# The second stage in 155 tiles of 128 rows with both products in plain f32, and the norms' second halves a slot later

## The diff under test

SLOTS goes from 256 to 128, so the second stage has 155 tiles (16384 / 128 + 27) of 128 rows instead of 91. Its first product is one plain f32 product with W1 as it lies in the input, not three fp32r products; the split of W1 into two parts and its copy in DRAM are gone, and the biases stay in SBUF, where ACT finds them by a register. The rings become 16, 8 and 8 tiles. DVE's order of work in the second stage is interleaved anew. In the first stage, steps 6 and later of both norms (those that need ScalarE's first guess) move to the next tile's slot, statistics run 9 tiles ahead instead of 7, the routing groups are cut as 1, 1, 2 and seven of 4, and a group of 4 routes in thirds. The function that reads a tile's plan is the same.

```diff
 PAIRS = [(a, b) for a in range(E) for b in range(a + 1, E)]
 NP = len(PAIRS)
-SLOTS = 256
-SUB = SLOTS // P
+SLOTS = 128
 REGION = TOKENS + SLOTS
 
 PTILES = TOKENS // SLOTS + NP - 1
 WORDS = (PTILES + 3) // 4
-W1_ROW = 2 * H + HC
+
+COLS = (PTILES + P - 1) // P
 
 
 NORM_GROUPS = [1, 3] + 7 * [4]
-ROUTE_GROUPS = [1, 3] + 6 * [4] + [2, 1, 1]
+ROUTE_GROUPS = [1, 1, 2] + 7 * [4]
 SIZES = sorted(set(ROUTE_GROUPS))
 MOST = 4 * G
-STATS_AHEAD = 7
+STATS_AHEAD = 9
 CAST_AHEAD = 3
-W1_SPLIT = 4
 NORM_AHEAD = 3
-X_RING = 10
+X_RING = 12
 ADJ_RING = 10
-EARLY = 80
 
 LN1 = 10
 LN2 = 9
 DEG = 3
 ROUTE = 27
 
+SHARES = {1: [27], 2: [18, 27], 3: [9, 18, 27], 4: [9, 18, 27, 27]}
+
 
 SP_FILLS = 4
 ACT_FILLS = 12
 
 ROWS_AHEAD = 3
-ROWS_RING = 8
-W1_RING = 4
-OUT_RING = 4
+ROWS_RING = 16
+W1_RING = 8
+OUT_RING = 8
...
@@ -111,10 +111,10 @@
         n, i = ROUTE_GROUPS[own], k - ROUTE_FIRST[own]
     else:
         n, i = 1, 0
-    return j, 1 + ROUTE * i // n, 1 + ROUTE * (i + 1) // n
-
-
-def gnn_moe(nc, x, adj, w_msg, w_upd, gnn_bias, gate_w, gate_b, w1, b1, w2, b2, out, scratch, w1_dram):
+    return j, 1 + (SHARES[n][i - 1] if i else 0), 1 + SHARES[n][i]
+
+
...
@@ -385,26 +368,24 @@
...
-                load_adj(k)
-
-                if k == X_RING:
-                    sp.dma_start(w1_raw[:], w1.rearrange("e d h -> d e h")).then_inc(w1_in, 16)
+                load_adj(k - X_RING + ADJ_RING)
+
+                if k == X_RING + 4:
                     with nc.allow_non_contiguous_dma(reason="8 KB of biases, once"):
                         for c in range(HC):
-                            sp.dma_start(w1_block[:, :, 2 * H + c].bitcast(F32), b1[:, c * P:c * P + P].rearrange("e h -> h e"))\
-                              .then_inc(w1_in, 16)
-                if k == X_RING + W1_SPLIT + 2:
-                    sp.wait_ge(w1_lo_ready, 1)
-                    sp.dma_start(w1_dram.rearrange("e h c -> h e c"), w1_block[:].bitcast(F32)).then_inc(w1_stored, 16)
-                if k == X_RING + W1_SPLIT + 6:
+                            sp.dma_start(b1_cols[:].rearrange("h (e c) -> h e c", c=HC)[:, :, c],
+                                         b1[:, c * P:c * P + P].rearrange("e h -> h e")).then_inc(w1_in, 16)
                     for c in range(HC):
                         sp.dma_start(w2_all[:, c].rearrange("h (e d) -> h e d", d=P),
                                      w2[:, c * P:c * P + P].rearrange("e h d -> h e d")).then_inc(w2_in, 16)
                     sp.dma_start(b2_rows[:], b2.rearrange("e d -> (e d)").partition_broadcast(P)).then_inc(w2_in, 16)
+
+            for k in range(TILES - X_RING + ADJ_RING, TILES):
+                load_adj(k)
...
@@ -424,33 +405,30 @@
                 if t < NP:
                     sp.wait_ge(filled[t], 16)
                 wait(sp, result_ready, t - ROWS_RING + 1)
-                sp.dma_start(pay_c[:, t % ROWS_RING].rearrange("q s c -> q (s c)"),
-                             scratch[bass.ds(planned[t][0], SLOTS)].rearrange("(q s) c -> q (s c)", s=SUB))\
+                sp.dma_start(pay_c[:, t % ROWS_RING], scratch[bass.ds(planned[t][0], SLOTS)])\
                   .then_inc(rows_in[t % ROWS_RING], 16)
 
             def load_w1(t):
-                wait(sp, gel_ready, 2 * (t - W1_RING + 1))
+                wait(sp, hid_done, 2 * (t - W1_RING + 1))
                 for i in range(2):
-                    sp.dma_start(w1_s[:, t % W1_RING, i].bitcast(F32),
-                                 w1_dram[bass.ds(planned[t][1 + i] & 7, 1)].rearrange("o h c -> (o h) c"))\
+                    sp.dma_start(w1_s[:, t % W1_RING, i], w1[bass.ds(planned[t][1 + i] & 7, 1)].rearrange("o d h -> (o d) h"))\
                       .then_inc(w1_s_in[t % W1_RING], 16)
 
 
             sp.wait_ge(plan_ready, 1)
-            sp.wait_ge(w1_stored, 16)
-            for t in range(W1_RING):
+            for t in range(W1_RING // 2):
                 read_plan(t)
                 load_w1(t)
             sp.wait_ge(scattered, 16 * GRAPHS)
-            for t in range(W1_RING):
+            for t in range(W1_RING // 2):
                 load_rows(t)
-            for t in range(W1_RING, PTILES):
+            for t in range(W1_RING // 2, PTILES):
                 read_plan(t)
                 load_rows(t)
                 load_w1(t)
 
             for i in range(OUT_RING):
-                sp.wait_ge(out_stored[i], 32 * len(range(i, PTILES, OUT_RING)))
+                sp.wait_ge(out_stored[i], 16 * len(range(i, PTILES, OUT_RING)))
...
@@ -600,7 +565,7 @@
                 nc.scalar.activation(power2[:, 0:n], top2[:, 0:n], ACT.Exp).then_inc(powers_ready, 1)
 
             for k in range(-STATS_AHEAD, TILES + 1):
-                if inside(k + 2):
+                if inside(k + 2) and k + 2 > 0:
                     keep_xt1(k + 2)
                 if inside(k + 1):
                     keep_h(k + 1, 0)
@@ -612,18 +577,18 @@
                     take_powers(share[0])
                 if share and share[1] <= 9 < share[2]:
                     take_second_power(share[0])
-                if inside(k + NORM_AHEAD):
+                if inside(k + NORM_AHEAD) and k + NORM_AHEAD > 0:
                     normalise(k + NORM_AHEAD)
                 if inside(k + CAST_AHEAD):
                     cast_adj(k + CAST_AHEAD)
                 if ends(NORM_GROUPS, k + STATS_AHEAD) is not None:
                     first_guess(ends(NORM_GROUPS, k + STATS_AHEAD))
+                if k == -STATS_AHEAD:
+
+                    normalise(0)
+                    keep_xt1(0)
                 if ends(ROUTE_GROUPS, k) is not None:
                     second_guess(ends(ROUTE_GROUPS, k))
-                if k == W1_SPLIT:
-                    act.wait_ge(w1_in, 3 * 16)
-                    nc.scalar.activation(w1_block[:, :, 0:H], w1_raw[:], ACT.Copy).then_inc(w1_hi_ready, 1)
-
...
@@ -633,26 +598,32 @@
             for p in range(SP_FILLS, ACT_FILLS):
                 fill(act, at[p - SP_FILLS], p)
 
-            def round_xt(t):
+            def keep_xt(t):
                 act.wait_ge(xt_done, t + 1)
                 wait(act, hid_done, 2 * (t - 1))
-                nc.scalar.activation(xt_hi[:, t % 2], ps_xt[t % 2][:, 0:SLOTS], ACT.Copy).then_inc(xt_hi_ready, 1)
-
-            def gelu(t, i):
+                nc.scalar.activation(xt[:, t % 2], ps_xt[t % 2][:, 0:P], ACT.Copy).then_inc(xt_ready, 1)
+
+            def gelu(t, i, e):
                 act.wait_ge(hid_done, 2 * t + i + 1)
                 wait(act, y_done, t - 1)
-                bias = w1_s[:, t % W1_RING, i, 2 * H:].bitcast(F32)
                 for c in range(HC):
-                    last = nc.scalar.activation(gel[:, t % 2, HC * i + c], ps_hid[:, t % 2, i, c], ACT.Gelu,
-                                                bias=bias[:, c:c + 1])
+                    last = nc.scalar.activation(gel[:, t % 2, HC * i + c], ps_hid[t % 2][i][:, c], ACT.Gelu,
+                                                bias=b1_cols[:, bass.ds(e * HC + c, 1)])
                 last.then_inc(gel_ready, 1)
 
+            act.wait_ge(plan_ready, 6)
+            act.wait_ge(w1_in, 2 * 16)
+            word = None
             for t in range(-2, PTILES):
                 if 0 <= t + 2 < PTILES:
-                    round_xt(t + 2)
+                    keep_xt(t + 2)
                 if 0 <= t + 1 < PTILES:
-                    gelu(t + 1, 0)
-                    gelu(t + 1, 1)
+                    n = t + 1
+                    if n % 4 == 0:
+                        word = act.value_load(words[0:1, n // 4:n // 4 + 1])
+                    shift = 6 * (n % 4)
+                    gelu(n, 0, (word >> (shift + 3)) & 7)
+                    gelu(n, 1, (word >> shift) & 7)
...
@@ -926,31 +895,42 @@
                             route(routed, step)
                             step += 1
 
+
+                norm_dev, second_dev = ends(NORM_GROUPS, ahead - 1), ends(ROUTE_GROUPS, k - 1)
+
                 degrees(k, 1)
-                routes(1)
+                second_norm(second_dev, 6)
                 degrees(k, 2)
-                routes(1)
+                second_norm(second_dev, 7)
                 degrees(k, 3)
+                second_norm(second_dev, 8)
                 row_statistics(ahead, 0)
                 if inside(k):
                     mean_messages(k)
+                second_norm(second_dev, 9)
                 row_statistics(ahead, 1)
                 if inside(k):
                     graph_output(k)
+                first_norm(norm_dev, 6)
                 row_statistics(ahead, 2)
+                first_norm(norm_dev, 7)
                 routes(1)
+                first_norm(norm_dev, 8)
                 row_statistics(ahead, 3)
+                first_norm(norm_dev, 9)
+                routes(1)
+                first_norm(norm_dev, 10)
+                output_statistics(k, 0)
                 routes(1)
                 first_norm(norm, 1)
                 first_norm(norm, 2)
```

(203 more changed lines are left out.)

64 lines of the change are left out of this document (21 added, 43 removed).

## The computation

```python
def gnn(x, adj, W_msg, W_upd, bias):              # x: 128 x 128 x 128, adj: 128 x 128 x 128
    a = adj.astype(x.dtype)
    h = jnp.einsum('bnf,fu->bnu', x, W_msg)
    msg_sum = jnp.einsum('bij,biu->bju', a, h)
    deg = jnp.sum(a, axis=1)
    messages = jnp.where(deg[..., None] > 0, msg_sum / jnp.maximum(deg, 1.0)[..., None], 0.0)
    return jax.nn.relu(jnp.einsum('bnf,fu->bnu', x, W_upd) + messages + bias)

def ffn(x, gate_w, gate_b, W1, b1, W2, b2):       # 16384 tokens, D = 128, H = 256, 8 experts
    probs = jax.nn.softmax(xf @ gate_w + gate_b, axis=-1)
    top2_vals, top2_idx = jax.lax.top_k(probs, 2)
    cw = zeros((N, 8)).at[arange(N)[:, None], top2_idx].add(top2_vals)
    # sum over the experts: cw * (gelu(xf @ w1 + b1) @ w2 + b2)

x = x + gnn(layernorm(x), adj, ...)
x = x + ffn(layernorm(x), ...)
```

## Baseline

| what | value |
|---|---|
| time, median of 3 runs | 635.21 us (634.42 to 636.31) |
| the profiled execution, its own time | 636.12 us |
| its span in the profile | 634.5 us |
| busy share of the span: PE / DVE / ACT / POOL | 81% / 80% / 52% / 52% |
| granted TensorE clock, mean of the span | 0.901 |
| first stage, routing and scatter, until the first rows come back | about 0 to 299 us |
| second stage | about 299 to 634 us |

### Its profile

How to read it: one execution, slowest core, us unless ns; L and a number is a source line. 1 busy time by engine, 2 the same in 40 slices (tenths; PEclk the granted TensorE clock), 3 DMA queues, 4 the chain that set the end, 5 groups by cost and what they waited for, 6 DMA issues and landing times.

```text
span 634.5 us, 15571 instructions
## 1 busy us (share of the span) xinstructions
PE 514.4 (81%) x3806; PEld 480.1 (76%) x3806; DVE 506.4 (80%) x2139; ACT 331.2 (52%) x808; POOL 329.9 (52%) x375
## 2 busy tenths in 40 slices
PE   1786981878888787410999999999999999999992
PEld 0675871667676676300999999999999999999992
DVE  5497783777989878950799899999989999998993
ACT  2767661566767564100555555555555555555550
POOL 3002180454575747768356565656555655555554
PEclk9989876878979798555899999999999999999998
DMA  8742119643431101168777777777777778777730
GB/s 225 200 109 85 49 49 259 174 134 97 127 101 57 53 32 52 57 152 267 198 224 213 205 224 217 230 231 207 241 234 221 223 224 236 213 219 212 217 89 0
DMA packets 92711, 103.99 MB, mean 164 GB/s; under 512 B 14035, under 2 KB 63469, under 8 KB 92624
## 3 DMA queue, kind: packets, MB, share of 16 engines
q1 hardware_dynamic: 80208, 82.37, 45.7%
q0 software_dynamic: 10688, 19.33, 9.2%
q10 hardware_dynamic: 1728, 1.29, 0.9%
HBM read 79.90 MB, written 26.56 MB: 168 GB/s over the span
## 4 chain that ended last, share of the span: by engine, by line
DVE 45%; PE 18%; issue 15%; ACT 7%; POOL 5%; DVEq 4%; DMA 3%; POOLq 1%; ACTq 0%; SPq 0%
DVE xn L1068 8%; DVE with_low L1076 7%; DVE plus_low L1096 7%; DVE with_both L1081 7%; PE ps_h L1141 6%; DVE xt_lo L1060 4%; ACT xn L553 4%; POOL scratch L521 4%; PE ps_agg L1156 3%; DVE pre L739 2%; PE ps_gate L1165 2%; PE ps_t L1131 2%; PE ps_t L1148 2%; DVE result L1101 2%; DVEq L1081 2%
## 5 line engine op out<-in xcount | busy, mean ns | idle before, releaser
L536 POOL DMA_INDIRECT out<-result,out_at x182 | 183.2, 1007 | 141.7 <-DVE result L1101 111.6
L1237 PE MATMUL ps_y<-w_all,gel 128*128 x1456 | 177.0, 275 | 0.0
L1237 PEld LDWEIGHTS ps_y<-w_all,gel 128*128 128x128 f32 x1456 | 170.2, 192 | 0.0
L646 ACT ACTIVATE gel<-ps_hid,w_s 128x256 f32<-128x256 f32 x364 | 142.8, 474 | 32.8 <-PE ps_hid L1228 32.8
L521 POOL DMA_INDIRECT scratch<-pay_early,rows_at x80 | 81.0, 1013 | 131.6 <-DVE pay_early L913 66.7
L1226 PE MATMUL ps_hid<-xt_hi,w_s 128*128 128x256 f32 x364 | 110.9, 305 | 0.0
L639 ACT ACTIVATE xt_hi<-ps_xt 128x256 fp32r<-128x256 f32 x91 | 34.9, 384 | 138.8 <-PE ps_xt L1214 135.2
L1227 PE MATMUL ps_hid<-xt_lo,w_s 128*128 128x256 f32 x364 | 103.1, 283 | 0.0
L1228 PE MATMUL ps_hid<-xt_hi,w_s 128*128 128x256 f32 x364 | 103.0, 283 | 0.0
L1081 DVE SCALAR_TENSOR_TENSOR with_both<-b_rows,pay_c,with_low 128x128 f32<-128x128 f32 x182 | 56.0, 349 | 25.9 <-DVE with_low L1076 25.9
L1141 PE MATMUL ps_h<-w_c,xt 128*128 128x256 f32 x256 | 70.6, 426 | 0.0
(11 more groups left out here) (168 smaller groups left out, 751.4 us busy)
## 6 DMA issues: line engine op xcount, KB each, us to landing
w_s<-w_dram SPq DMA_DIRECT2D x182, 257.0 KB
pay_c<-scratch SPq DMA_DIRECT2D x91, 133.0 KB, 2.2
xs<-in_x SPq DMA_DIRECT2D x32, 256.0 KB, 3.7
adjs<-in_adj SPq DMA_DIRECT2D x32, 256.0 KB, 4.2
out<-result,out_at POOLq DMA_INDIRECT x182
scratch<-zeros POOLq DMA_DIRECT2D x16, 133.0 KB, 4.9
w_dram<-w_block SPq DMA_DIRECT2D x1, 2056.0 KB, 9.2
scratch<-pay_early,rows_at POOLq DMA_INDIRECT x80
```

Source lines behind the costliest of these rows:

```text
L536: pool.indirect_dma_start(out_rows, bass.IndirectOffsetOnAxis(out_at[:, t % OUT_RING, s:s + 1], 0), result[:, t % OUT_RING, s], None, boun ...
L646: last = nc.scalar.activation(gel[:, t % 2, HC * i + c], ps_hid[:, t % 2, i, c], ACT.Gelu, bias=bias[:, c:c + 1])
L1237: last = nc.tensor.matmul(ps_y[t % 2][:, s, i], gel[:, t % 2, HC * i + c, s * P:s * P + P], w2_all[:, c, bass.ds(e * P, P)], start=c == 0, ...
```

## Timing with the edit

The kernel now needs 26.0% more time.

The changed kernel takes 799.72 us (798.96 to 801.63, 4 runs) against 635.51 us before (634.42 to 636.31, 4 runs): a ratio of 1.2595, 95% interval 1.2566 to 1.2624. The profiled execution has a span of 799.5 us.

A forecast was written before the change was run, and what follows sets the result against it. The prediction took SP's plan reads and DMA issues, 3.2 us a tile, to bound the second stage: about 283 us to the first rows load, plus 5, 483 and 10, about 780 us; it forecast 778 us, range 740 to 805.

The forecast's parts named there:

- SyncE takes 3.2 us a tile and does not shrink with the tile: Second stage: reading three plan numbers and issuing three DMA costs 3.2 us a tile, hidden under 3.52 before the change.
- The sign that gave it away: Second stage, trace before: 1.68 us between W1 issues and next rows load went to reading the plan, no ring full.
- TensorE would need about 2.0 us a tile: Second stage: eight plain f32 passes per product and one turn, about 2.0 us on PE for a halved tile.
- The strongest counter-case: Second stage: deeper rings remove a 1.68 us wait, PE sets 155 times 2.0 us, about 608 us; faster given 0.08.
- The sum: Whole kernel: first rows load about 283 us, four loads 5, 151 tiles at 3.2 us 483, end 10; about 780 us.
- The first stage gives back some 13 us: First stage: some 13 of 22.8 us DVE waited for ScalarE's guesses go; first rows load from 296 to about 283.
- The rival that the transfers, in smaller packets, set the pace: Second stage, posed with the experiments: DMA transfers set the pace; doubled W1 bytes would give 1000 us or above; no chance stated.

## Review

### Why the prediction was right

The main cause: SyncE's own work for one tile of the second stage, about 3.17 us whether the tile has 256 or 128 rows, became the slowest part when the tile was halved. It reads three numbers of the plan into registers (1.45 us, and 1.68 us with the steps up to the next load) and issues three loads (0.33 us each, and small steps between). Before, it was hidden, and only just: a tile took 3.52 us, in which TensorE was busy nearly all the time (279.4 of the 280 us from 320 to 600 us), and SyncE itself waited there for a full ring for 10.2 us in all. Now TensorE and VectorE need about 1.9 us a tile, SyncE still over 3, and there are 155 tiles instead of 91. Two runs show it from both sides, with the same transfers and arithmetic: with the plan read twice the changed kernel took 1015.1 us, with a read of one number and a packed word 702.4 us, against 799.7 us.

Point by point:

- *SyncE takes 3.2 us a tile and does not shrink with the tile.* Right. In the trace after, 84 of 150 rows' loads stand 3.17 to 3.20 us behind the one before, and SyncE waits for nothing from 320 to 770 us. The sign that gave it away stood in the trace before: gaps of 1.68 us between loads where no ring was full, and the first four plans read with nothing to wait for.
- *TensorE would need about 2.0 us a tile.* Right: 1.90 us, with W1 of all experts resident and SyncE down to one number and one load a tile (593.2 us). The strongest counter-case, about 608 us with TensorE at the pace, thus had TensorE's price right. Its condition was that the 1.68 us between loads are a wait that deeper rings remove, and this failed: with 16 tiles of rows and 8 of W1 the gap is still 1.68 us in an undisturbed tile, for the producer is never stopped by a full ring.
- *The sum.* It put the first rows load at 283 us, 5 us for the first four loads, 151 tiles at 3.2 us and 10 us at the end, 781 us; the forecast was 778. Measured: 276.8, then 3.6 us to the fifth load, 150 distances of 3.36 us on average (503.3 us from 280.39 to 783.72), and 15.8 us from the last rows load to the end, 799.5 us. The mis-sized term is the tile: I took its undisturbed length for its mean. Counted over SyncE's timeline, 123 of 150 pairs of W1 issues take 0.9 us, and the others up to 2.2; the mean pair is 1.03 us, the mean gap in which the plan is read 1.72. So the tiles took 20 us more than the sum had; the start came 6 us earlier and the four loads took 1.4 us less, the end took 6 us more, and together that is the 18.5 us by which the sum was short. That the start and the end erred by as much in opposite directions is luck. The trace before already held the mean tile: 3.51 us, less the 0.13 us of it that SyncE waited, is about 3.4.
- *The first stage gives back some 13 us.* Right in kind, and more: VectorE's waits for ScalarE's guesses fell from 22.8 us to 7.8 (another 2.4 us of idle time at the same line have no releaser in the trace), and the first rows load came 19.4 us earlier. The end of routing moved further, from 272.8 to 240.9 us. But GpSimd still had scatters of the group before to issue, stood still for 7 us in the middle for a reason that the trace does not name, and paid for the last group's 16 scatters in full, as forecast; it ended them at 275 instead of 295 us. How much of the 19.4 us is the later second half of the norms, and how much the other groups, the earlier statistics or W1's missing split, was not tried.

The rival that the transfers, in smaller packets, set the pace is out: with twice the bytes in every W1 load the DMA engines moved 196 GB/s instead of 117, and the time was 803.3 us instead of 799.7. The Trainium skill, Perfetto Trace Analysis, section "What 'DMA-bound' means", lists the sequencer that issues DMA as a limit of its own, to be known by a track of solid DMA slices, and names large descriptors as what matters then. The trace agrees that the issuing engine can be the limit, but not with the mark: its three DMA slices make 1.0 of 3.17 us, and most of the rest is register work. As many descriptors of twice the size left the time as it was; the same bytes in fewer, larger descriptors were not tried.

That SyncE's work lay just under the pace before is shown by the kernel before with its plan read twice: 756.7 us against 637.4, that is 119 of the 126 us that 87 tiles with 1.45 us more could cost.

### What to carry to other kernels

Before halving a tile, list what each tile costs whatever its size, register reads and DMA issues on the issuing engine above all, and multiply it by the new number of tiles, with the mean of many tiles and not the shortest: an engine that the page does not count as busy can be at 3.4 of 3.5 us. Its room is read from its own queue, from its waits and from gaps at places where no buffer can be full; a consumer's wait "for DMA" does not tell a slow transfer from one that was issued late. What helped here is fewer reads a tile (one packed word for four tiles took 97 us off), and one read and one load a tile, with W1 resident, brought it to 593.2 us; the deeper rings of this change did not, for they are never full. The Trainium skill, DMA: Bandwidth & Descriptors, section "Rules for kernel authors", says that spreading DMA over several engines saves only the sequencer's issue time, which was a part of what was short here (1.0 of 3.17 us); no run here tried it.

### What the runs showed of the hardware

- Reading three numbers from SBUF into SyncE's registers took about 1.45 us: one load of 0.66 us, then three register operations of 0.15 us with small steps around each. Reading them a second time right behind took 1.45 us more. With the steps ahead of the next load, 1.68 us lay between two issues. With one number the load took 0.28 us (chain of waits of the changed kernel with a read of one number and a packed word):

```profile
455.02 0.28 SPq L402
455.30 0.03 issue
455.33 0.15 SPq L402
```

- The time to issue a load of 128 rows was 0.33 us for rows of 532 bytes, 1,024 bytes and 2,048 bytes alike; what a load brings does not show in it. Some single issues took longer, 1.10 us in the row below (chain of waits of the changed kernel), with the same instruction at 0.33 us in the tiles beside it. They go with packets of the queue that the page calls "instruction" (q8): from 285 to 784 us it moved 26 packets of 16 KB, some 19 us apart, and each of the 17 pairs of W1 issues that took over 1.3 us has one within half a microsecond of it. Some pairs of 0.91 us have one too, and what holds the issue up was not tried.

```profile
324.40 0.33 SPq L414
...
324.98 1.10 SPq L414
```
